# Delta-rule products on four quarters of the array, and probabilities transposed in latent attention

**Profiler page.** One profiled execution on the slowest core, in us unless ns is written; L12 is line 12 of the kernel. 1 busy time (PEld: TensorE's weight loads), 2 busy tenths in 40 slices (PEclk: granted clock), 3 DMA queues, 4 the chain that ended last, 5 costly groups with the idle time before them and its releaser, 6 DMA issues.

```text
span 4667.6 us, 126328 instructions
## 1 busy us (share of the span) xinstructions
PE 4272.5 (92%) x56106; PEld 2979.7 (64%) x56106; DVE 2422.5 (52%) x4680; ACT 1503.5 (32%) x2372; POOL 1342.1 (29%) x1142
## 2 busy tenths in 40 slices
PE   5767999999999999999999987999996679999995
PEld 2335888888888888888888874453444433333334
DVE  4345666666776666767666642223444313333324
ACT  2113444443444444444444421111221023333330
POOL 0003444444444444444444430000000012222210
PEclk8888999999999999999999998998998789999997
DMA  1010000000000000000000001000000300000000
GB/s 54 0 41 28 24 10 12 24 10 24 10 9 24 11 25 10 9 24 9 24 10 12 10 4 36 0 13 1 2 1 19 91 1 1 1 1 1 1 1 19
DMA packets 67814, 70.75 MB, mean 15 GB/s; under 512 B 21257, under 2 KB 63113, under 8 KB 67113
## 3 DMA queue, kind: packets, MB, share of 16 engines
q1 hardware_dynamic: 67274, 62.66, 5.0%
HBM read 55.83 MB, written 4.46 MB: 13 GB/s over the span
## 4 chain that ended last, share of the span: by engine, by line
PE 90%; DVE 5%; ACT 1%; issue 1%; DMA 1%; SPq 1%; POOL 0%; DVEq 0%; POOLq 0%; ACTq 0%
PE ps L1507 9%; PE ps L1574 7%; PE ps L1594 7%; PE ps L1592 6%; PE ps L374 5%; PE ps L1097 5%; PE ps L1112 5%; PE ps L1679 4%; PE ps L1660 4%; PE ps L390 3%; PE ps L1087 3%; PE ps L1602 2%; PE ps L749 2%; PE ps L736 2%; PE ps L1651 2%; PE ps L1626 2%
## 5 line engine op out<-in xcount | busy, mean ns | idle before, releaser
L2043 DVE SCALAR_TENSOR_TENSOR XT<-ps,arena,XT 128x256 f32<-128x256 f32 x1344 | 642.9, 482 | 92.5 <-ACT XT L1789 60.3
L1917 POOL TENSOR_TENSOR arena<-arena 128x512 f32<-128x512 f32 x384 | 416.0, 1091 | 751.1 <-PE ps L1574 748.1
L1594 PE MATMUL ps<-arena 64*64 64x64 f32 x10240 | 571.9, 219 | 2.4 <-issue 2.4
L1594 PEld LDWEIGHTS ps<-arena 64*64 64x64 f32 x10240 | 513.2, 135 | 24.9 <-issue 24.9
L1592 PE MATMUL ps<-arena 64*64 64x64 f32 x8192 | 503.7, 220 | 22.5 <-ACT arena L1822 18.6
L1507 PE MATMUL ps<-arena,fold 128*128 128x268 f32 x1792 | 484.1, 403 | 11.9 <-DMA late<-in_B_wo 7.7
L1592 PEld LDWEIGHTS ps<-arena 64*64 64x64 f32 x8192 | 448.5, 135 | 57.3 <-ACT arena L1822 43.8
L1789 ACT ACTIVATE XT<-ps,arena 128x256 f32<-128x256 f32 x448 | 211.7, 472 | 771.7 <-PE ps L1507 771.7
L1284 DVE TENSOR_REDUCE arena<-ps 128x1 f32<-128x512 f32 x256 | 175.7, 690 | 432.6 <-PE ps L1097 432.5
L1574 PEld LDWEIGHTS ps<-fold,arena 64*64 64x64 f32 x10240 | 328.6, 135 | 73.3 <-issue 67.2
L1507 PEld LDWEIGHTS ps<-arena,fold 128*128 128x128 f32 x1792 | 319.9, 190 | 77.7 <-issue 7.9
(11 more groups left out here) (299 smaller groups left out, 7498.6 us busy)
## 6 DMA issues: line engine op xcount, KB each, us to landing
arena<-B_gam SPq DMA_DIRECT2D x128, 128.0 KB, 4.1
fold<-in_B_wqkv SPq DMA_DIRECT2D x8, 896.0 KB, 6.5
late<-in_B_wg SPq DMA_DIRECT2D x8, 384.0 KB, 7.3
late<-in_B_wo SPq DMA_DIRECT2D x8, 384.0 KB, 7.6
arena<-in_D_qbp SPq DMA_DIRECT2D x6, 512.0 KB
arena<-in_D_qbn SPq DMA_DIRECT2D x1, 3072.0 KB
X<-in_x SPq DMA_DIRECT2D x1, 2048.0 KB, 8.2
B_xn<-XN SPq DMA_DIRECT2D x1, 2048.0 KB, 7.9
```

The costliest lines, as they stand in the source:

```text
L1594: last = mm(dst[h:h + 64, 1, cols], Xm[h:h + 64, cols], TT[h:h + 64, n % 2, cols], start=True, stop=True)
L1917: tt(units(ML[:, l % 2, :]), units(W0[:, n % 2, :]), lev[:, l, :].unsqueeze(1).to_broadcast([P, 8, CH]), ALU.mult)\
L2043: ins = stt(dst, raw[:, :, 3 - far:CH + 3 - far], cwt[:, n // NC % 2, 4 * m + 3 - far:4 * m + 4 - far], dst, ALU.mult, ALU.add)
```

**Old kernel.**

| what | before |
| --- | --- |
| time, median of 3 (us) | 4668.34 (4667.81 to 4668.96) |
| profiled execution: time, span (us) | 4669.45, 4667.6 |
| mean granted TensorE clock | 0.956 |
| busy share PE, DVE, ACT, POOL | 92%, 52%, 32%, 29% |
| chain that ended last: PE, DVE, ACT, DMA | 90%, 5%, 1%, 1% |

**Reference program.**

```python
# gated delta rule, for each sequence and head, token by token
S = S * exp(g_t)
delta = (v_t - k_t @ S) * beta_t
S = S + outer(k_t, delta)
o_t = (q_t * scale) @ S            # then rmsnorm, silu gate, output projection, an FFN
# latent attention
q = rmsnorm(x @ q_a_w.T, q_a_ln) @ q_b_w.T        # q_nope, q_pe of 64 each, 16 heads
c, k_pe = split(x @ kv_a_w.T)                     # c has 32 columns; rope on q_pe, k_pe
k_nope, v = split(rmsnorm(c, kv_a_ln) @ kv_b_w.T)
out = softmax(query @ key.T / sqrt(128)) @ v @ o_w.T
```

**Patch.** In the delta rule the units of two heads in four are "crossed": their values, queries and transposed inverse lie on the other half of the partitions, so that products of plain units (rows and output on the same half) alternate with products of crossed ones (rows on one half, output on the other). The products X, the first of the two Y, the turning of the first inverse, the solve and the products with the updates are issued in this alternation; crossed transposes are made by a product with the identity, and ScalarE makes crossed copies of the first inverse. PSUM banks and the order of the work on each engine are changed as well. In latent attention the exponential is taken in the natural orientation, with the maximum as its bias and the sum as a side output; four transposes on TensorE turn each 128x512 block of probabilities, ScalarE and VectorE copy them by turns, and reciprocals of the sums are spread by products with the identity. Four weights of that stage are loaded one stage earlier.

```diff
@@ B_tensor
+                def turn_crossed(dst, src):
+                    for half in range(2):
+                        last = mm(dst[64 * (1 - half):64 * (1 - half) + 64, :], src[:, 64 * half:64 * half + 64], ident[:, :],
+                                  start=True, stop=True)
+                    return last
...
                 def invert_x(n, l):
-                    for u in range(8):
-                        for h in (0, 64):
-                            last = mm(dst[h:h + 64, 0, 64 * u:64 * u + 64], ML[h:h + 64, l % 2, 64 * u:64 * u + 64],
-                                      Tm[h:h + 64, 64 * u:64 * u + 64], start=True, stop=True)
+                    for j in range(4):
+                        plain, crossed, out = slice(64 * j, 64 * j + 64), slice(256 + 64 * j, 320 + 64 * j), slice(64 * j, 64 * j + 64)
+                        for h, o in ((0, 64), (64, 0)):
+                            mm(dst[h:h + 64, 0, out], ML[h:h + 64, l % 2, plain], Tm[h:h + 64, plain], start=True, stop=True)
+                        for h, o in ((0, 64), (64, 0)):
+                            last = mm(dst[o:o + 64, 1, out], ML[h:h + 64, l % 2, crossed], Tm[h:h + 64, crossed], start=True, stop=True)
                     last.then_inc(b["xp"], 1)
...
                 def invert_y(n, l):
-                    for u in range(8):
-                        cols = slice(64 * u, 64 * u + 64)
-                        if l < 5:
+                    if l < 5:
+                        for j in range(4):
                             for h in (0, 64):
-                                mm(dst[h:h + 64, 0, cols], TT[h:h + 64, n % 2, cols], Xm[h:h + 64, cols], start=True, stop=True)
-                        for h in (0, 64):
-                            last = mm(dst[h:h + 64, 1, cols], Xm[h:h + 64, cols], TT[h:h + 64, n % 2, cols], start=True, stop=True)
+                                mm(dst[h:h + 64, 0, crossed[j]], TT[h:h + 64, n % 2, plain[j]], Xm[h:h + 64, plain[j]], start=True, stop=True)
+                            for h, o in ((0, 64), (64, 0)):
+                                last = mm(dst[h:h + 64, 1, crossed[j]], TT[o:o + 64, n % 2, crossed[j]], Xm[o:o + 64, crossed[j]],
+                                          start=True, stop=True)
+                        last.then_inc(b["yp"], 1)
+                    for e, cols in enumerate((plain, crossed)):
+                        if e and l < 5:
+                            pe.wait_ge(b["yp"], 9 * n + 2 * l - 1)
+                        for j in range(4):
+                            for h in (0, 64):
+                                last = mm(dst[h:h + 64, e, plain[j]], Xm[h:h + 64, cols[j]], TT[h:h + 64, n % 2, cols[j]], start=True, stop=True)
                     last.then_inc(b["yp"], 1)
...
                 def solve(n):
+                    for j in range(4):
+                        for h, o in ((0, 64), (64, 0)):
+                            mm(cp[h:h + 64, 0, 96 * j:96 * j + 96], TT[h:h + 64, n % 2, 64 * j:64 * j + 64],
+                               R_[h:h + 64, 96 * j:96 * j + 96], start=True, stop=True)
+                        for h, o in ((0, 64), (64, 0)):
+                            last = mm(cp[h:h + 64, 1, 96 * j:96 * j + 96], TT[o:o + 64, n % 2, 256 + 64 * j:320 + 64 * j],
+                                      R_[o:o + 64, 384 + 96 * j:480 + 96 * j], start=True, stop=True)
@@ D_sync
+                if si:
+                    sp.wait_ge(s_x, NT * (si - 1))
+                sp.wait_ge(sD_s, 64)
+                sp.dma_start(qbn, d["D_qbn"]).then_inc(sD_s, 16)
+                sp.dma_start(kvbK, d["D_kvbK"]).then_inc(sD_s, 16)
+                sp.dma_start(owT, d["D_ow"].rearrange("(h p) e -> p h e", p=P)).then_inc(sD_s, 16)
+                sp.dma_start(kvbV, d["D_kvbV"]).then_inc(sD_s, 16)
@@ D_tensor
-                def top(v):
...
-                def turned(s):
...
+                def turn(u):
+                    pe.wait_ge(sD_ex, u + 1)
+                    if u >= 2:
+                        pe.wait_ge(sD_tv if u % 2 else sD_ta, u // 2)
+                    for j in range(4):
+                        last = nc.tensor.transpose(bank[2 + u % 2][:, j * P:(j + 1) * P], Pn[:, u % 3, j * P:(j + 1) * P], ident[:, :])
+                    last.then_inc(sD_tr, 1)
                 def mix(m):
+                    for j in range(4):
+                        for b in range(B):
+                            mm(bank[4][32 * b:32 * b + 32, cols], C_[:, 4 * b + j, :], PTd[:, m % 2, b, j * P:(j + 1) * P],
+                               start=j == 0, stop=j == 3)
+                    pe.wait_ge(sD_rv, m + 1)
                     for b in range(B):
-                        mm(bank[4][32 * b:32 * b + 32, :], C_[:, 4 * b + t, :], PTd[:, m % 2, b, :], start=t == 0, stop=t == 3)
-                    for b in range(B):
-                        last = mm(bank[5][32 * b:32 * b + 32, :], ones[:, 0:32], PTd[:, m % 2, b, :], start=t == 0, stop=t == 3)
+                        last = mm(bank[5][32 * b:32 * b + 32, cols], rvb[:, m % 2, b, :], ident[:, :], start=True, stop=True)
                     last.then_inc(sD_mi, 1)
@@ D_scalar
+                        nc.scalar.activation(Pn[:, u % 3, :], bank[NATURAL[u % 3]][:, :], ACT.Exp, bias=nbd[:, u % 16:u % 16 + 1],
+                                             accum_out=smd[:, u % 16:u % 16 + 1]).then_inc(sD_ex, 1)
```

More of the change, by code:

```diff
@@ L18 @@
 TOPK = L // 8
-ARENA = 26200
+ARENA = 26416
 f32 = mybir.dt.float32
@@ L935, in build @@
             sD_nr = sem("D_maxima")
[L936 to L939, removed]
+            sD_tr = sem("D_probabilities_turned_psum")
+            sD_ta = sem("D_probabilities_turned_by_scalar")
+            sD_tv = sem("D_probabilities_turned_by_vector")
+            sD_rv = sem("D_reciprocal_sums")
+            sD_rc = sem("D_reciprocal_sums_spread")
             sD_ex = sem("D_exponentials")
@@ L1001, in D_sync @@
                 sp.dma_start(qa2, d["D_qaT"].rearrange("(k p) e -> p k e", p=P)).then_inc(sD_w, 16)
[L1002 to L1008, removed]
             def D_tensor(pe, si, inst):
                 mm = nc.tensor.matmul
-                pe.wait_ge(sD_w, 176)
+                if si:
+                    pe.wait_ge(s_x, NT * si)
+                pe.wait_ge(sD_s, 128)
                 def value_products(r):
@@ L1130, in D_tensor @@
                     if 0 <= s < 16 * NH:
[L1131 to L1134, removed]
+                        turn(s)
+                    if s % 4 == 2 and 0 <= s // 4 - 1 < 4 * NH:
                         mix(s // 4 - 1)
@@ L1173, in D_scalar @@
                 for g in range(GS):
-                    n, v, s = g % 16, g // 4 - 5, g - 38
-                    if 0 <= s < 16 * NH:
-                        act.wait_ge(sD_st, s + 1)
+                    n, u, s = g % 16, g - 18, g - 21
+                    if 0 <= u < 16 * NH:
+                        act.wait_ge(sD_nr, u + 1)
+                        if u >= 3:
+                            act.wait_ge(sD_tr, u - 2)
+                        if u >= 16:
+                            act.wait_ge(sD_rv, u // 4 - 3)
+                        nc.scalar.activation(Pn[:, u % 3, :], bank[NATURAL[u % 3]][:, :], ACT.Exp, bias=nbd[:, u % 16:u % 16 + 1],
+                                             accum_out=smd[:, u % 16:u % 16 + 1]).then_inc(sD_ex, 1)
+                    if 0 <= s < 16 * NH and s % 2 == 0:
+                        act.wait_ge(sD_tr, s + 1)
                         if s >= 8:
                             act.wait_ge(sD_mi, s // 4 - 1)
[L1179 to L1184, removed]
+                        nc.scalar.activation(PTd[:, s // 4 % 2, s % 4, :], bank[2][:, :], ACT.Copy).then_inc(sD_ta, 1)
+                    if s % 16 == 3 and 0 <= s // 16 - 1 < NH:
+                        h = s // 16 - 1
+                        act.wait_ge(sD_mi, 4 * h + 4)
+                        if h:
+                            act.wait_ge(sD_od, h)
+                        nc.scalar.activation(recd[:, :], bank[5][:, :], ACT.Copy).then_inc(sD_rc, 1)
                     if n % 4 == 3 and g < 16 * NH:
@@ L1270, in rotated, with reciprocals @@
                     if h >= 3:
-                        dve.wait_ge(sD_st, 16 * (h - 3) + 12 + b + 1)
+                        dve.wait_ge(sD_nat, 16 * (h - 3) + 12 + b + 1)
                     nc.vector.tensor_tensor(QTd[0:QK, h % 3, b * L:(b + 1) * L], bank[6][0:QK, :], cosr[0:QK, b * L:(b + 1) * L],
                                             ALU.mult).then_inc(sD_qc, 1)
[L1275 to L1278, removed]
+                def reciprocals(m):
+                    dve.wait_ge(sD_ex, 4 * m + 4)
+                    if m >= 2:
+                        dve.wait_ge(sD_mi, m - 1)
+                    rv = rvd[:, 4 * (m % 2):4 * (m % 2) + 4]
+                    link(nc.vector.reciprocal(rv, smd[:, 4 * (m % 4):4 * (m % 4) + 4]))
```

(145 more changed lines are left out.)

268 lines of the change are left out of this document (111 added, 157 removed), and 2 rows, old and new, of the table s_names.

**Forecast.** The prediction took TensorE to bound both the delta-rule and attention loops. Its sum was 4668 - 240 (delta rule) - 145 (attention) - 25 (weights) = 4258 us, stated as 4260 us, range 4140 to 4390.

**Outcome.** Change in run time: -8.9%.

| what | before | after |
| --- | --- | --- |
| time, median (us) | 4668.61 | 4253.35 (4250.64 to 4257.13) |
| ratio, with its 95% interval | | 0.9111 (0.9096 to 0.9127) |
| profiled span (us) | 4667.6 | 4250.1 |
| mean granted TensorE clock | 0.956 | 0.955 |

A forecast was written before the change was run, and what follows sets the result against it.

The forecast's parts named there:

- The delta rule, forecast at 240 us: Delta-rule loop: four-quarter products, less crossed transposes, take 325 us off TensorE, of which 240 us count as time saved.
- 345 were forecast: Delta rule, TensorE: 270 us from X, Y and first-inverse turning, plus 75 us from solve and products with the updates.
- 22 ns on four quarters: Delta rule: estimated time of a 64-column instruction on four quarters, against 35 ns on the two diagonal quarters.
- The crossed transposes, allowed 20 us: Delta rule: crossed transposes become plain products, two per transposed block; 20 us of TensorE allowed for 320 blocks.
- The 85 us set aside for stalls: Delta rule: 240 of 325 us counted, with VectorE near 80% and the inverse's levels going through TensorE, ScalarE, VectorE in turn.
- the 800 us that would have made the kernel slower: Delta rule: inverse's levels wait 12 us in each of 68 iterations, over 800 us, giving about 5070 us; slower: 0.06.
- The attention, forecast at 145 us: Latent attention: 260 and 50 us saved, 143 us of transposes added, about 165 us net, less 20: 145 us.
- The second scores: Latent attention: the second score product goes, saving 260 us.
- the sums' products: Latent attention: sums by ones, 66.6 us, shrink to a quarter, 50 us less.
- the turning of the maxima, called off the path: Latent attention: the maxima's detour through a DMA goes, off the path, with no saving counted.
- the 20 us allowed for shorter products in the mix: Latent attention: 20 us taken off the gain for shorter products with more weight loads.
- The weights, forecast at 25 us: Latent attention's weights: loading a stage earlier takes away most of a 34 us wait, saving 25 us.

**Why the prediction was right in its sum, and in which steps it was not.**

The prediction was 4260 us, in a range of 4140 to 4390, and the kernel took 4253.35. The main cause is as forecast: TensorE bounds both loops, and its work got less, 283 us in the delta rule and 170 us in the attention by the busy times of the two loops. Of the three terms of the sum, two were 20 us off in opposite directions, and the third came out for another reason than the one named.

- **The delta rule, forecast at 240 us, gave 221.5.** That 64-column products on four quarters keep TensorE busy for less was right and is shown: with the crossed products addressed to the plain ones' quarters, the number and sizes of all instructions the same, the kernel took 4581.06 us, 328 more, and TensorE was busy 2448 us in the loop instead of 2094. So the four quarters took 354 us off TensorE, where 345 were forecast. The price behind that was right too: an instruction was to take 22 ns on four quarters instead of 35, by busy time over count, and the X products take 21.5. The distance between starts is another measure of the same thing, 14.5 ns instead of 29 to 30.
- **The crossed transposes, allowed 20 us, cost 52.** This step of the sum failed. With plain transposes in their place the kernel took 4201.64 us. One instruction became four for each of 320 blocks; the allowance was not worked out from the two products per block and two instructions per product that the prediction itself counted. Some 20 us of other work on TensorE came on top, as all that the change adds beside the four quarters is 71 us. The projections' products, which the forecast left out, are busy 526.4 us instead of 484.1, and other lines a little less; why was not run. Together: 354 - 71 = 283 us, where 345 - 20 = 325 were forecast.
- **The 85 us set aside for stalls were 62**, the growth of TensorE's idle time in the loop (55 to 117 us). 46.5 us of that idle time, in 129 waits of at most 0.9 us, is X waiting for VectorE's addition into the transposed inverse, where X before waited 4.0 us in all for VectorE. Two reasons offer themselves. In the code the crossed half of X writes a second PSUM bank, which Y uses too, so that X must now wait until both additions have read Y; before, X needed only the bank that the addition into T freed. And the order of the work on TensorE is new: in those 129 steps X starts within 0.1 us of the addition's end, while in the kernel before it never did and started over 0.6 us behind the last addition in 310 of 319 steps. Neither was run apart, so which of them it is stays open. Another 22.7 us, in 63 waits, is the plain values' transposes waiting for VectorE; against that, Y's waits for ScalarE went from 18.6 to 1.0 us. VectorE itself is busy 71% of the loop, where nearly 80% was forecast. So the largest stall fell where the forecast looked for it, between the levels of the inverse, but nowhere near the 800 us that would have made the kernel slower.
- **The attention, forecast at 145 us, gave 165.** With this part alone in the kernel before, its early loads included, that kernel took 4474.62 us instead of 4670.58. The second scores left as forecast (260.4 us), the transposes cost 155.5 us where 143 were forecast, and the sums' products went from 66.6 to 25.7 us (41, forecast 50). Two smaller terms were missed: the turning of the maxima, called off the path, was also a product on TensorE, 24.4 us of busy time in a loop with 3.4 us of idle time; and the 20 us allowed for shorter products in the mix weren't used up, 68.2 us before and 69.2 after. 260.4 + 24.4 + 40.9 - 155.5 - 1.0 = 169 us. VectorE and ScalarE, busy 35% and 33% of that loop before, are at 56% and 62%: the turned copies and the exponentials fit beside TensorE.
- **The weights, forecast at 25 us, gave 27 between the loops**, but only in part for the reason named. The step that failed is that the loading one stage earlier takes most of the wait away: with the loads back in their stage and all else as changed, the median rose by 13 us only, with overlapping intervals of the ratios, and the wait was 17.7 us instead of the 34.0 of the kernel before. Half or more belongs to something else, probably that the first products wait for four new loads and no longer for eleven; that stays open.

The errors partly offset each other: the transposes and the other work on TensorE cost some 50 us more than allowed, while the quarters gave 9 us more, the stalls took 23 less, and the attention gave 20 more. That the sum, 4258 us, lies within 5 us of the time, nearer than two of its terms, is luck.

**What to carry to other kernels.**

Where products of 64 rows and 64 columns fill a loop that TensorE bounds, arrange the data so that neighbours in the queue use all four quarters. Price it by one measure throughout: here the difference in busy time per instruction (35 to 22 ns, and 47 to 29 with 96 columns) gave 345 us of TensorE work, the difference in the distance between starts (29 to 14.5 ns, and 42 to 21 with 96 columns) gives about 380, and 354 were measured. Don't add the busy times of two lines that run at the same time. Price also what the arrangement asks for elsewhere: here the rest of the delta rule's change cost 104 us of the loop when the quarters were not shared, and about half of that is what the crossed transposes cost in the changed kernel, 52 us, with four instructions per block in place of one. And when a detour is dropped because it is off the critical path, count the instructions that it leaves on the bounding engine.

**What the runs showed of the hardware.**

With the plain products put first and the crossed ones behind them in the program, the records show crossed ones starting while six plain instructions ahead of them had not yet started (from 1807.39 us in the step shown, ten of 16 being under way or done), and so in 319 of the 320 X steps. That run lost 139 us, where keeping all products on two quarters lost 328: a good part of the concurrency appears even without alternation, over the last instructions of a group. Alternating them gave 14.5 ns per instruction, half of the 29 ns on two quarters.
